# Folding and attention of the first layer in one block, folded values projected per batch, and another order at the start of the experts

**Profile.** One profiled execution on the slowest core, in us unless ns is written; L12 is line 12 of the kernel. 1 busy time (PEld: TensorE's weight loads), 2 busy tenths in 40 slices (PEclk: granted clock), 3 DMA queues, 4 the chain that ended last, 5 costly groups with the idle time before them and its releaser, 6 DMA issues. The chain is left out here.

```text
span 1673.6 us, 17736 instructions
## 1 busy us (share of the span) xinstructions
PE 1394.6 (83%) x6984; PEld 1001.2 (60%) x6984; DVE 594.6 (36%) x1094; ACT 409.1 (24%) x720; POOL 405.6 (24%) x353
## 2 busy tenths in 40 slices
PE   6848889893899999999945888884899999999971
PEld 4527778683687887877833656663755555555530
DVE  2323453543344415224043558565321121211110
ACT  3313232221342222222203342432211111111100
POOL 0000120110122524225132222223222333323331
PEclk9879999896999999999976989998699999999986
DMA  8964434232330200101017010015699999999985
GB/s 253 350 223 92 89 94 120 51 76 90 124 114 1 76 1 31 45 1 51 1 38 275 1 51 26 26 51 213 271 330 391 389 395 393 393 393 398 393 301 104
DMA packets 110109, 280.82 MB, mean 168 GB/s; under 512 B 18526, under 2 KB 32734, under 8 KB 109520
## 3 DMA queue, kind: packets, MB, share of 16 engines
q1 hardware_dynamic: 86608, 232.04, 38.5%
q0 software_dynamic: 10432, 22.53, 5.9%
q10 hardware_dynamic: 12992, 25.17, 4.1%
HBM read 232.02 MB, written 54.53 MB: 171 GB/s over the span
## 5 line engine op out<-in xcount | busy, mean ns | idle before, releaser
L791 POOL TENSOR_TENSOR f_h_lo<-f_h,f_h_hi 128x512 fp32r<-128x512 f32 x64 | 85.4, 1335 | 279.0 <-ACT f_h_hi L914 279.0
L972 DVE TENSOR_TENSOR f_h<-f_relu 128x512 f32<-128x512 f32 x64 | 56.7, 885 | 239.6 <-ACT f_relu L911 231.0
L102 PE MATMUL f_tb<-f_xt_hi,up_hi 128*128 128x512 f32 x256 | 103.3, 404 | 5.0 <-ACT f_relu L911 3.6
L1321 POOL DMA_INDIRECT out_tokens<-e_y,tok_scatter x32 | 46.3, 1447 | 238.9 <-ACT e_y L1807 104.0
L103 PE MATMUL f_tb<-f_xt_hi,up_lo 128*128 128x512 f32 x256 | 102.8, 402 | 0.0
L104 PE MATMUL f_tb<-f_xt_lo,up_hi 128*128 128x512 f32 x256 | 102.8, 402 | 0.0
L102 PE MATMUL f_acc<-dn_hi,f_h_hi 128*128 128x512 f32 x256 | 101.3, 396 | 0.0
L103 PE MATMUL f_acc<-dn_hi,f_h_lo 128*128 128x512 f32 x256 | 101.2, 395 | 0.0
L104 PE MATMUL f_acc<-dn_lo,f_h_hi 128*128 128x512 f32 x256 | 101.1, 395 | 0.0
L1547 PE MATMUL l_banks<-e_wd,e_ht 128*64 128x512 f32 x384 | 94.5, 629 | 3.4 <-DVE e_ht L2050 3.4
L2048 DVE TENSOR_TENSOR e_h<-e_sg,l_banks 128x384 f32<-128x384 f32 x32 | 17.7, 554 | 209.7 <-PE l_banks L1522 209.7
(11 more groups left out here) (266 smaller groups left out, 3128.2 us busy)
## 6 DMA issues: line engine op xcount, KB each, us to landing
e_wg<-in_L_ffn_w_gate SPq DMA_DIRECT2D x32, 1536.0 KB, 21.4
e_wu<-in_L_ffn_w_up SPq DMA_DIRECT2D x32, 1536.0 KB, 25.5
e_wd<-in_L_ffn_w_down SPq DMA_DIRECT2D x32, 1536.0 KB, 22.8
v_hi_d<-f_v2hi ACTq DMA_DIRECT2D x16, 512.0 KB, 4.8
v_lo_d<-f_v2lo ACTq DMA_DIRECT2D x16, 512.0 KB, 6.1
a_v_hi<-v_hi_d SPq DMA_DIRECT2D x16, 512.0 KB, 6.8
a_v_lo<-v_lo_d SPq DMA_DIRECT2D x16, 512.0 KB, 10.2
f_wq<-in_L_xattn_Wq SPq DMA_DIRECT2D x16, 256.0 KB, 3.4
```

The costliest lines, as they stand in the source:

```text
L102: pe.matmul(out, l_hi, r_hi, start=first, stop=False)
L791: pool.tensor_tensor(h_lo[:, c % 2, :], h_f[:, :], h_hi[:, c % 2, :].bitcast(F32), ALU.subtract)\
L972: dve.tensor_tensor(h_f[:, :], relu[:, :], relu[:, :], ALU.mult).then_inc(h_done, 1)
L1321: pool.indirect_dma_start(dst, bass.IndirectOffsetOnAxis(tok_scatter[:, j, q:q + 1], 0), y[j * CAP:(j + 1) * CAP, q % 2, :], None, bounds_ ...
```

**Timings so far.**

| what | value |
|---|---|
| time, median of 3 runs | 1677.98 us (1672.04 to 1679.14) |
| profiled execution: its time, its span | 1675.38 us, 1673.6 us |
| TensorE busy (matmul) | 1394.6 us, 83% of the span |
| VectorE, ScalarE, GpSimd busy | 594.6, 409.1, 405.6 us |
| DMA, mean over the span | 168 GB/s, 280.82 MB |
| DMA in the first four of 40 slices (41.8 us each) | 253, 350, 223, 92 GB/s |
| mean granted TensorE clock | 0.92 of full speed |

**Computes.**

```python
q_hk   = (x_norm @ Wq.T).reshape(b, s, H, K)
q_big  = einsum('bshk,hkq->bshq', q_hk, w_kc_q)
q_r    = einsum('bshq,hqr->bhsr', q_big, W_qr)      # Wq, w_kc_q, W_qr fold into one matrix "a" per head
k_r    = einsum('bld,hdr->bhlr', kv_rope, W_kr)     # "kbd"
attn   = softmax(einsum('bhsr,bhlr->bhsl', q_r, k_r))
ctx_c  = einsum('bhsl,bld->bhsd', attn, kv_rope)
out    = einsum('bhsd,hkd->bshk', ctx_c, w_kc_kv).reshape(b, s, H * K) @ Wo.T   # kv_rope, w_kc_kv, Wo fold into "v2"
```

**Change tried.** The two functions of the first attention become one block. The queries and the values per head (`v_heads`) are folded for pairs of heads; the projection of the values by `Wo` is done in the attention, per batch, in 64-row halves, with batch b + 1's first half of the heads formed during batch b's last four steps. The values no longer pass through DRAM; `Wo` stays in SBUF. The tokens of batch 0 are loaded and transposed during the folding.

```diff
-        fold_block(nc, d, semaphores, ident, row_consts, consts_ld, consts_set,
-                   a_hi, a_lo, kbd, v2_hi_d, v2_lo_d)
-        attn0_block(nc, semaphores, ident, row_consts, a_hi, a_lo, kbd, v2_hi_d, v2_lo_d, x0, x1)
+        layer0_block(nc, d, semaphores, ident, row_consts, x0, x1)
...
+    NBUF = 3
+    X_TURN = 3
...
         def _(sp):
+            def load_pair(p):
+                u, h = p % NBUF, slice(2 * p, 2 * p + 2)
+                if p >= NBUF:
+                    sp.wait_ge(v_full, p - NBUF + 1)
+                    sp.wait_ge(a_full, p - NBUF + 1)
+                for dst, src in (
+                        (kcq_t[:, u, :, :, :], d["w_kc_q_t"][h, :, :].rearrange("h (p t) k -> p h t k", p=P)),
+                        (w_qr[:, u, :, :, :], d["L0_xattn_W_qr"][h, :, :].rearrange("h (p t) r -> p h t r", p=P)),
+                        (kckv_t[:, u, :, :], d["w_kc_kv_t"][h, :, :].rearrange("h p k -> p h k")),
+                        (wq[:, u, :, :], d["L0_xattn_Wq"].rearrange("(h k) i -> k h i", h=H0)[:, h, :])):
+                    sp.dma_start(dst, src).then_inc(pair_ld[u], 16)
...
+            load_pair(0)
+            sp.dma_start(ident[:, :], d["identity"]).then_inc(ident_ld, 16)
             norm.load(sp, x_in, 0)
+            for p in range(1, PAIRS):
+                load_pair(p)
+            for b in range(4):
+                sp.dma_start(wo_t[:, 4 * b:4 * b + 4, :], d["wo_t"].rearrange("(h k) o -> k h o", h=H0)[:, 4 * b:4 * b + 4, :])\
+                    .then_inc(wo_ld, 16)
...
+            def projected_values(b, i):
+                wait_bank(("v", b, i))
+                if b == 0:
+                    pe.wait_ge(v_copied, i + 1)
+                    pe.wait_ge(wo_ld, 64)
+                for j in range(2):
+                    mm = pe.matmul(tb[j * L:(j + 1) * L, uses.bank(("v", b, i)), :], v_heads[:, 2 * i + j, b * L:(b + 1) * L],
+                                   wo_t[:, 2 * i + j, :], start=True, stop=True)
                 mm.then_inc(t_full, 1)
...
-            turn_tokens(0)
+            for p in range(PAIRS):
+                if p + 1 < PAIRS:
+                    fold_queries(p + 1)
+                fold_a(p)
+                if p + 1 < PAIRS:
+                    fold_values(p + 1)
+                if p == X_TURN:
+                    turn_tokens(0)
             for b in range(NB):
-                for i in range(PR + 1):
+                for i in range(PAIRS):
                     queries(b, i)
-                scores(b, 0)
-                queries(b, PR + 1)
-                scores(b, 1)
-                queries(b, PR + 2)
-                queries(b, PR + 3)
+                    if i < PR:
+                        if b == 0:
+                            projected_values(b, i)
+                        projected_values(b, PR + i)
+                    if i == PR:
+                        scores(b, 0)
+                    if i == PR + 1:
+                        scores(b, 1)
...
                     values(b, m)
+                    if m >= PR and b + 1 < NB:
+                        projected_values(b + 1, m - PR)
```

Each projected pair is emptied from its bank by ScalarE (high part) and VectorE (low part), as the folded values were. In the second layer, ScalarE copies the raw shared weights after the last batch's tokens are scaled and copied for the router, the second shared chunk's turns, copies and splits move into the first expert step, and in GpSimd's queue each gather goes ahead of one more scatter:

```diff
-            act.wait_ge(raw_ld, 48)
-            for i in range(2):
-                act.copy(split[i][0][:, :, :], raw[i]).then_inc(ws_hi, 1)
             act.wait_ge(xn_stored[1], 16)
             shared_high(0, 0)
             shared_high(0, 1)
             scale_routed(NB - 1)
             for k in range(KT):
                 routed_copy(NB - 1, k)
+            act.wait_ge(raw_ld, 48)
+            for i in range(2):
+                act.copy(split[i][0][:, :, :], raw[i]).then_inc(ws_hi, 1)
             router_exp(NB - 1)
...
-            shared_turn(1, 0)
-            shared_turn(1, 1)
             turn_rows(0)
             for q in range(QS):
                 gate_up(q)
+                if q == 0:
+                    shared_turn(1, 0)
+                    shared_turn(1, 1)
...
                     gather(q + 2)
-                if late.get(q - 1, (0, 9))[1] == 3:
-                    add_shared(late[q - 1][0])
-                scatter(q)
+                if q > 0:
+                    scatter(q - 1)
+                    if late.get(q - 1, (0, 9))[1] == 3:
+                        add_shared(late[q - 1][0])
+            scatter(QS - 1)
```

More of the change, by code:

```diff
@@ L45 @@
 QS = NE // 2
-NSTAGE = 4
 NW = 4
@@ L181, in token_block @@
     return x_dram[bass.ds(b * S, S), :].rearrange("(t p) d -> p t d", p=P)
[L185 to L295, removed]
-                    act.copy(a_hi[:, :, bass.ds(h * R0, R0)],
-                             psum[:, bank, 0:KT * R0].rearrange("p (t r) -> p t r", t=KT)).then_inc(a_hi_done, 1)
-                    act.wait_ge(v2_stored[u], p * 32)
-                    for c in range(2):
-                        act.wait_ge(v2_full, h * 2 + c + 1)
-                        act.copy(v2_hi[:, u, c, :], psum[:, bank + 2 + c, :]).then_inc(v2_hi_done, 1)
-                    act.wait_ge(v2_hi_done, h * 2 + 2)
-                    act.wait_ge(v2_lo_done, h * 2 + 2)
-                    for dst, src in ((v2_hi_d, v2_hi), (v2_lo_d, v2_lo)):
-                        act.dma_start(dst[bass.ds(h, 1), :, :].rearrange("a (c p) o -> p (a c) o", p=P),
-                                      src[:, u, :, :].bitcast(F32)).then_inc(v2_stored[u], 16)
-            for u in range(NBUF):
-                act.wait_ge(v2_stored[u], ROUNDS * 32)
-        @block.vector
-        def _(dve):
-            dve.wait_ge(consts_ld, 96)
-            dve.tensor_tensor(kv_cos[:, :], ctx_t[:, :], cos_t[:, :], ALU.mult).then_inc(rope_done, 1)
-            dve.tensor_tensor(kv_sin[:, :], ctx_rot[:, :], sin_t[:, :], ALU.mult).then_inc(rope_done, 1)
-            dve.wait_ge(rope_done, 2)
-            dve.tensor_tensor(kv_rope[:, :], kv_cos[:, :], kv_sin[:, :], ALU.add).then_inc(rope_done, 1)
-            with dve.Fori(0, ROUNDS) as p:
-                for u in range(NBUF):
-                    h = p * NBUF + u
-                    bank = 4 * (u % 2)
-                    dve.wait_ge(fq_full, h + 1)
-                    dve.tensor_copy(fold_q[:, u, :], psum[:, bank, 0:R0]).then_inc(fq_copied, 1)
-                    dve.wait_ge(a_hi_done, h + 1)
-                    dve.tensor_tensor(a_lo[:, :, bass.ds(h * R0, R0)],
-                                      psum[:, bank, 0:KT * R0].rearrange("p (t r) -> p t r", t=KT),
-                                      a_hi[:, :, bass.ds(h * R0, R0)].bitcast(F32), ALU.subtract).then_inc(a_lo_done, 1)
-                    for c in range(2):
-                        dve.wait_ge(v2_hi_done, h * 2 + c + 1)
-                        dve.tensor_tensor(v2_lo[:, u, c, :], psum[:, bank + 2 + c, :],
-                                          v2_hi[:, u, c, :].bitcast(F32), ALU.subtract).then_inc(v2_lo_done, 1)
@@ L415, in attn0_block, with queries_uses @@
     X_AT = 5
+    NBUF = 3
+    X_TURN = 3
+    def queries_uses(b):
+        for i in range(PAIRS):
+            yield ("q", b, i)
+            if i < PR:
+                if b == 0:
+                    yield ("v", b, i)
+                yield ("v", b, PR + i)
     def batch_uses(b):
-        out = [("q", b, i) for i in range(PAIRS)]
+        out = list(queries_uses(b)) + [("p", b, 0)]
         for m in range(M):
-            out.append(("p", b, m))
-            if m == X_AT and b + 1 < NB:
+            if m + 1 < M:
+                out.append(("p", b, m + 1))
+            if m + 1 == X_AT and b + 1 < NB:
                 out += [("x", b + 1, k) for k in range(KT)]
-        return out
-    order = [("x", 0, k) for k in range(KT)] + [u for b in range(NB) for u in batch_uses(b)]
-    uses = BankUses(order, {"x": "dve", "q": "act", "p": "dve"})
-    highs = {u: n + 1 for n, u in enumerate(u for u in order if u[0] != "q")}
+            if m >= PR and b + 1 < NB:
+                out.append(("v", b + 1, m - PR))
+        return out
+    order = [("kra", 0), ("krd", 1), ("kra", 2), ("krd", 3)] + [("x", 0, k) for k in range(KT)]
+    order += [u for b in range(NB) for u in batch_uses(b)]
+    uses = BankUses(order, {"kra": "act", "krd": "dve", "x": "dve", "q": "act", "p": "dve", "v": "dve"})
+    highs = {u: n + 1 for n, u in enumerate(u for u in order if u[0] in "xpv")}
     with ExitStack() as ctx:
@@ L434, in attn0_block, with fb @@
         xt_hi, xt_lo = sb("a0_xt_hi", [P, KT, S], F32R), sb("a0_xt_lo", [P, KT, S], F32R)
-        q = sb("a0_q", [P, PAIRS, S])
         probs = sb("a0_probs", [P, 2, HH, L])
         pt_hi, pt_lo = sb("a0_pt_hi", [P, 2, PR, P], F32R), sb("a0_pt_lo", [P, 2, PR, P], F32R)
+        mx, sm, rc = sb("a0_mx", [P, 2, HH]), sb("a0_sm", [P, 2, HH]), sb("a0_rc", [P, 2, HH])
+        with ExitStack() as folding:
+            def fb(name, shape, dt=F32):
+                return folding.enter_context(nc.sbuf_tensor(name, shape, dt))
+            ctx_t, ctx_rot, cos_t, sin_t = (fb(n, [P, C]) for n in ("f_ctx", "f_rot", "f_cos", "f_sin"))
```

(199 more changed lines are left out.)

57 lines of the change are left out of this document (15 added, 42 removed).

**Outcome.** Run time went down by 2.7%.

| what | value |
|---|---|
| time, median of 4 runs | 1629.34 us (1624.2 to 1632.64) |
| ratio to the kernel before | 0.9725, 95% interval 0.9695 to 0.9756 |
| profiled execution: its time, its span | 1624.2 us, 1622.4 us |

The account below looks back on a forecast made before the run. TensorE was taken to pace folding and attention, with waits between them, and the weight stream to limit the second layer after routing. Sum: 1678 - 62 + 33 + 4 - 5 = 1648 us, range 1626 to 1666 us.

Parts of the forecast that it names:

- The queries begin 62 us earlier: First layer: without the values' projection, folding ends near 70 us and queries begin 62 us before their old start near 132 us.
- The sum: Folding: 18.0 + 13.3 + 10.7 = 42.0 us of TensorE work stays, beginning near 20 us and ending near 62 us.
- the loads of the pairs, which were not to bind: Folding: pair loads of about 9.8 MB take 33 us at 300 GB/s, so they should not limit it.
- The 8 us added for the transposes of batch 0 and for copies: Folding: batch 0's sixteen transposes and some waits for copies move its end from near 62 us to 70 us.
- The projection costs 33 us in the attention, and batch 0 costs 4 more: Attention: 64 half-width matmuls overlap in pairs, adding 33 us; batch 0's doubled evictions may add 4 us.
- the strongest way to a slower kernel (81 us of projection): Attention: halves do not overlap, projection takes 81 us, 87 at the busy share; kernel 1702 us; chance of slower 0.05.
- the 4 us for evictions: Attention, batch 0: double the evictions through two banks may cost 4 us more.
- The store and reload of the folded values lie beside TensorE's work: First layer: the folded values' DRAM store and reload vanish, but they overlap TensorE's work; no gain was counted.
- Routing first recovers 5 us; the weight stream keeps the rest: Second layer: of 15.3 us TensorE idle ahead of the shared turns, routing first recovers 5 us; the limiting weight stream keeps the rest.
- The order of gathers and scatters is worth nothing: Second layer, expert steps: the changed order of gathers and scatters was priced at nothing.

**Why the prediction was right, and where its sizes were off.**

The prediction was 1648 us, 30 us faster; the kernel took 1629.34 us, inside the range of 1626 to 1666 and near its lower end. The main cause of the gain is the first layer: with the second layer's order of the kernel before, the change still gives 29.4 us of the 46 that its ratio of 0.9725 is worth. And the larger part of that is TensorE no longer standing still between folding and attention: with the first batch's tokens loaded and turned only after the folding, the kernel was 22.4 us slower. Each of these differences is uncertain by some 7 to 8 us. Of the 16 us that the prediction lacks, 11.5 lie in the second layer (16.5 us measured, 5 forecast) and some 4 in the first (29.4 measured, 25 forecast); that the range still held the time is owed to its width.

- **The queries begin 62 us earlier.** The direction was right; 71.4 us were measured (134.2 to 62.8 us), 66 to 69 us in the five further traces with the same first layer. That the folding ended near 62 us as forecast is in part luck. The sum took 42.0 us of matmuls from 20 us on; they began at 12 us (18 before), took 45.6 us at a lower granted clock (0.80 from 20 to 62 us against 0.89 from 20 to 108 us before), and TensorE waited 4.3 us for the loads of the pairs, which were not to bind. The short waits for copies inside the old folding, 7.8 and 5.9 us, went too, and the sum had no term for them. The 8 us added for the transposes of batch 0 and for copies were too many: the transposes kept TensorE busy for 2.3 us, with 1.0 us of waiting, inside the folding. The clock between the stages stayed higher, 0.96 granted from 60 to 80 us against 0.64 from 100 to 130 us before.
- **The projection costs 33 us in the attention, and batch 0 costs 4 more.** 39.8 us were measured from the first query to the last store, beside 37 forecast. (By the prediction's own rows 30 us at a busy share of 0.93 are 32 us, not 33.) The halves of a pair do overlap: 64 matmuls of 64 columns took 33.6 us, 0.53 us each or 1.05 us a pair, against 1.26 us for one of full width before, so the strongest way to a slower kernel (81 us of projection) did not come about. The Trainium skill, "TensorE: Matmul & The Clock Gate", Part 3, has matmuls whose outputs start at different partitions run at the same time in different column groups of the array; this trace agrees, with these 0.53 us. Of the 4 us for evictions 2.2 us appear, as TensorE's waits for the copies of projected values.
- **The store and reload of the folded values lie beside TensorE's work.** Nothing speaks against it, but they were not put back alone. After the 22.4 us for the tokens some 7 us of the first layer remain, no more than the uncertainty, for them, for the earlier start, for the waits inside the folding and for the cheaper projection together.
- **Routing first recovers 5 us; the weight stream keeps the rest.** Here ScalarE copies the last tokens for the router before it copies the raw weights of the shared expert. This step was too small. With the raw copies put back alone ahead of the routing the kernel was 10.5 us slower; the change lowers TensorE's wait ahead of the shared turns by 12.4 us. The stream did not keep the gain: TensorE's waits for weights were 17.8 us in that run and 20.1 us with the change, so the stream followed the experts' start. Its loads wait for slots that TensorE frees: with the change the load queue waited 85.5 us for gate and up matmuls and 88.5 us for down matmuls.
- **The order of gathers and scatters is worth nothing.** This step failed. With that order alone put back the kernel was 10.4 us slower. The chain of waits of the kernel before shows the reason, and the prediction did not follow it: the gather stood in one queue behind scatters that waited for the shared expert's accumulation to land, 11 to 12 us, so rows came late every fourth step, 23.9 us of TensorE's waits. With the gather ahead TensorE waits 1.0 us for rows, and then 20.1 us for weights.

Why 23.9 us of waits removed give some 10 us: behind the late rows stood the weight stream, close by, and it took much of the difference back. Loading only half of the down weights from the fourth step on made the changed order 21.4 us faster and took the weights off its chain. With all weights the changed order was 11.8 us ahead at the 17th of the 32 steps, counted from the first, and 6.3 us at the last; nearly all of its waits for weights lie between. With half of the down weights it was 16.6 us ahead at the last step (times of the whole kernel: 13.7 us apart). These leads are of single traces.

The two limits are not independent: with the old order and fewer weights the row waits fell from 25.1 to 10.6 us. What became shorter there is the queue's wait for scatters ahead of the accumulations, 34.0 to 19.9 us; the gathers (median 7.3 us in both) and the accumulations (11.9 and 12.1 us) landed no sooner. The Trainium skill, "Trainium Kernel Development and Optimization", Key Constraints, says that DMAs issued from the different queues run on the same 16 engines and interleave; the shorter waits for scatters with fewer weight bytes agree, the unchanged landings do not show it.

Two things stay open. The first is how the second layer's parts add up: its two orders, each put back alone, cost 10.5 and 10.4 us, and the whole of it 16.5 us. Each of the three is uncertain by about 8 us, so the sum may simply agree, or the moved turns of the second shared chunk, which were not tried alone, take some back. The second is the store and reload of the folded values, as said.

**What to carry to other kernels.**

A gap between two stages can be worth more than the work that is moved across it: here 22 of 29 us came from having the next stage's first tokens loaded and transposed during the stage before. Where one queue issues both the loads that the next step needs and stores that wait for others to land, put the loads first, and look for the stores on the chain of waits even if their engine is mostly idle. Before you count all of a removed wait as gain, find what stands next behind it: of 24 us of row waits here some 10 us were left, because the weight stream was close behind.

**What the runs showed of the hardware.**

TensorE came back from an idle stretch at a lower clock: after the 16.4 us without work, in the run that loads and turns the first tokens only after the folding, the granted clock was 0.71 from 75 to 95 us, and the first query matmuls left records of 0.63 us instead of 0.39. From the first query to the last store that run took 298.3 us (80.8 to 379.1); the change and the three runs with the same first layer and all weights took 294.8 to 296.0 us, so some 2 to 3 us of its time may be the slow start. A gap is not the only way there: with the raw copies put back alone TensorE came straight from the folding, and its first queries left records of 0.63 us as well, at a granted clock of 0.88 over the first 14.2 us, against 1.00 with the change.

An accumulating DMA of the shared expert's output (512 KB) took 11 to 12 us to land beside the weight stream, and 11.9 and 12.1 us in the median with all and with fewer weights under the old order. The scatters and the gather behind it in GpSimd's queue waited for it: before, 67.8 us in six waits.
